# Summing gathered expert rows with TensorE instead of VectorE, and gathers released one by one, beside windowed attention

## The chip, the cores and the metric

The kernel runs on one core of a Trainium2 chip. The metric is the device time of one execution in microseconds.

## The reference

The input x has 4 x 1024 tokens of 256 numbers. The output is x plus attention of the layer norm of x, plus a mixture of experts of the same layer norm:

```python
xn = _layernorm(x)
# attention: 16 heads of 16, each query sees keys at most 128 away
attn = einsum('bhqd,bhkd->bhqk', q, k) / sqrt(16); attn = where(|i - j| > 128, -1e9, attn)
out  = einsum('bhqk,bhkd->bhqd', softmax(attn), v) -> (b, t, 256) @ w_proj.T
# experts: 64 experts, the 8 best of each token by sigmoid(xn @ router_w), weighted; and a shared one
routed = sum over the 8 chosen of weight_e * (silu(xn @ gate_e) * (xn @ up_e)) @ down_e
x = x + out + shared + routed
```

## The kernel before

The program has five stages: project (layer norm, q, k, v, router), route (which expert gets which tokens), experts (writes the result of each slot, a row of 256 floats, to the DRAM tensor expert_rows), attend and merge (output projection and the last add into res, which is stored). The change lies in attend alone.

attend works on 64 pairs of batch and head in NG = 16 groups of HG = 4 heads. A group has TT = 8 steps j, one for each block of 128 keys; a step goes over its four heads hh. TensorE runs, for each (j, hh): the key scores of this group (scores_k, L1232), a product that adds the window's masks (L1217), and the query scores of the group ahead (scores_q, L1224); between the two pairs of heads it does the values products of the step before (L1245). Blocks at the edge (steps 0 and 7) have 256 columns, the others 384. ScalarE takes the exponentials (L1340). VectorE takes, from each query score, the negative row maximum (maxima, L1397), which goes by a transpose on TensorE (turn_maxima, L1259), a copy (L1416) and DMAs on the SP queue (L1185) into two more rows of qk; the next group's key scores wait for it at step 0 and step 4. Outputs are turned by TensorE (turn_outputs, L1268) and normalised by VectorE (L1423, L1426).

Query scores and turned pieces share a ring of RING = 3 PSUM banks. Each use is an entry with a number in a fixed order (ahead_entry, turn_entry). s1_ready counts entries written by TensorE and s1_free entries read by VectorE; an entry waits until the one three before it has been read (reach with RING - 1). A wrong or late entry therefore holds up everything behind it on both engines, since each engine runs its instructions in program order.

Beside this, the routed rows are collected. Each token tile n (of 32) needs K = 8 rows for each token, one gather for each k: an indirect DMA issued by GpSimd (gather, L1495) into yg[:, h, k, :], where h = n mod 2. In group g the tiles 2g and 2g + 1 are summed. The gathers of a tile go one after the other, as soon as the half h of yg has been summed for the tile before:

```python
pool.wait_ge(y_added, i * 2 + (h - 1))
```

VectorE sums a tile in five parts (combine): rows 0-1 plus 4-5 and 2-3 plus 6-7 (512 columns each), rows 0-1 plus 2-3 (512), row 0 plus row 1 (256; L1435), and into res (256; L1451). The table SUMS places the parts behind maxima of certain (j, hh): tile 2g at (0, 1), (1, 0), (1, 2), (2, 0), (2, 2), tile 2g + 1 at (4, 1), (5, 1), (6, 0), (6, 2), (7, 1). SP loads q and k of later groups at the group's boundary and after step 4.

Of the kernel before, what the change touches and what calls it, by code (L numbers as in the profile page):

```python
# [35 lines left out]
ALU = mybir.AluOpType  # L36
# [978 lines left out]
def attend(nc, ctx, keep, onorm):  # L1015
# [16 lines left out]
    def sems(name, n):  # L1032
# [20 lines left out]

    S1, S2, OB = 0, 3, 6
    RING = 3

    va_const, ones_set, va_ready = sem("va_const"), sem("ones_set"), sem("va_ready")
    qk_in, nrow_in = [sems("qk_in_a", 2), sems("qk_in_b", 2)], sems("nrow_in", 2)
# [4 lines left out]
    idx_ready, pool_tick, y_in, y_summed, y_added = (  # L1063
        sem("idx_ready"), sem("pool_tick"), sems("y_in", 2), sem("y_summed"), sem("y_added"))

    def is_first(g):
        return isinstance(g, int) and g == 0
# [18 lines left out]


    NAHEAD = HG * TT
    PER_GROUP = NAHEAD + 4
    M_LATE, O_0, O_1, M_EARLY = range(4)  # L1090
    TURN_AT = 0, 2, 3, 5

    def base(g):
        return NAHEAD + 2 if is_first(g) else g * PER_GROUP + (2 * NAHEAD + 3 - PER_GROUP)

    def is_last(g):
        return isinstance(g, int) and g == NG - 1

    def ahead_entry(g, j, hh):


        if isinstance(g, int) and g < 0:
            return j * HG + hh
        turns = (3,) if is_first(g) else range(4)
        return base(g) + (j * HG + hh + sum(TURN_AT[k] < j for k in turns))

    def turn_entry(g, k):


        if isinstance(g, int) and g < 0:  # L1110
            return NAHEAD + k
        if is_first(g):
            return base(g) + HG * (TURN_AT[k] + 1)
        if is_last(g):
            return base(g) + k
        return base(g) + (HG * (TURN_AT[k] + 1) + k)

    assert PER_GROUP % RING == 0 and PER_GROUP % 2 == 0

    def like(g):  # L1120

# [11 lines left out]
    def key_back(j, hh):  # L1133
# [7 lines left out]

    SUMS = {(0, 1): (0, 0), (1, 0): (0, 1), (1, 2): (0, 2), (2, 0): (0, 3), (2, 2): (0, 4),
            (4, 1): (1, 0), (5, 1): (1, 1), (6, 0): (1, 2), (6, 2): (1, 3), (7, 1): (1, 4)}

    def one_by_one(engine, group):

# [17 lines left out]
    with nc.Block() as block:  # L1166
# [41 lines left out]
        def _(pe):  # L1208
# [53 lines left out]
            def turn_outputs(read, half, g, k):  # L1262
# [6 lines left out]
                                               oT[:, (HT * half + t) * P:(HT * half + t + 1) * P], ident[:, :])  # L1269
                last.then_inc(s1_ready, 1)  # L1270

            def before_values(g, j):

                pe.wait_ge(p_ready, g * (HG * TT) + HG * (j + 1))
                if j == 0:
                    pe.wait_ge(va_ready, g * 2 + 1)
                    reach(pe, o_read, g * 2 - 1)
                if j == 3:
                    reach(pe, o_read, g * 2)
                if j == HT:  # L1280
                    pe.wait_ge(va_ready, g * 2 + 2)
# [5 lines left out]
            def step(g, b, q, j):  # L1287
                ahead = q_ahead(g, j)
                if j == 0:
                    pe.wait_ge(nrow_in[0], g * (16 * HG) + 16 * HG)  # L1290
                if j == CUT - 1:
                    pe.wait_ge(nrow_in[1], g * (16 * HG) + 16 * HG)
                if ahead is not None:
                    i = ahead[1]
                    carry, qq = divmod(q + ahead[0], 2)
                    if i in (0, 3):
                        pe.wait_ge(qk_in[qq][i // 3], (b + carry) * (16 * LOADS) + 16 * LOADS)
                before = (g, j - 1) if j > 0 else (g - 1, TT - 1)
# [10 lines left out]
                if j == TURN_AT[M_LATE] and not is_first(g):  # L1309
                    turn_maxima(g * 2 + 2, 1, g, M_LATE)  # L1310
                if j == TURN_AT[O_0] and not is_first(g):
                    turn_outputs(g * 2 - 1, 0, g, O_0)
                if j == TURN_AT[O_1] and not is_first(g):
                    turn_outputs(g * 2, 1, g, O_1)
                if j == TURN_AT[M_EARLY] and not is_last(g):
# [12 lines left out]
            before_values(NG - 1, TT - 1)  # L1328
            values(TT - 1, 0)
            for half in range(2):  # L1330
                turn_outputs(NG * 2 - 1 + half, half, NG - 1, O_1 + 1 + half)

        @block.scalar
        def _(act):
# [43 lines left out]
        def _(dve):  # L1378
# [7 lines left out]
            def maxima(g, i, hh):  # L1386


                lo, hi = window(i)
                place = ahead_entry(like(g), i, hh)  # L1390
                dve.wait_ge(s1_ready, ahead_entry(g, i, hh) + 1)

                reach(dve, s1_free, ahead_entry(g, i, hh) - 1)
                dve.sem_inc(dve_tick, 1)

                side = 0 if i > 0 else P
                nc.vector.tensor_tensor_reduce(masked[:, place % 2, 0:(hi - lo) * P],  # L1397
                                               ring_bank(place)[:, 0:(hi - lo) * P],
                                               mask_q[:, side:side + (hi - lo) * P], -1.0, -NEG, ALU.add, ALU.min,
                                               accum_out=nmax[:, hh, i:i + 1]).then_inc(s1_free, 1)  # L1400
# [29 lines left out]
            def combine(g, h, part):  # L1430


                n = g * 2 + h
                def add(to, a, b):
                    nc.vector.tensor_tensor(to, a, b, ALU.add).then_inc(y_summed, 1)  # L1435

                if part == 0:
                    dve.wait_ge(y_in[h], g * (16 * K) + 16 * K)
                    add(yg[:, h, 0:2, :], yg[:, h, 0:2, :], yg[:, h, 4:6, :])
                elif part == 1:  # L1440
                    add(yg[:, h, 2:4, :], yg[:, h, 2:4, :], yg[:, h, 6:8, :])
                elif part == 2:
                    dve.wait_ge(y_summed, n * 4 + 2)
                    add(yg[:, h, 0:2, :], yg[:, h, 0:2, :], yg[:, h, 2:4, :])
                elif part == 3:
                    dve.wait_ge(y_summed, n * 4 + 3)
                    add(yg[:, h, 0, :], yg[:, h, 0, :], yg[:, h, 1, :])
                else:
                    dve.wait_ge(y_summed, n * 4 + 4)
                    r = res[:, bass.ds(n, 1), :].rearrange("p o c -> p (o c)")  # L1450
                    nc.vector.tensor_tensor(r, r, yg[:, h, 0, :], ALU.add).then_inc(y_added, 1)  # L1451

            def group(g):
                for j in range(TT):
                    for hh in range(HG):
                        if not is_last(g):
                            maxima(g, j, hh)
                        if (j, hh) in SUMS:
                            combine(g, *SUMS[j, hh])
                    if j == TURN_AT[M_LATE] and not is_first(g):  # L1460
                        copy_maxima(g, 1, g, M_LATE)
                    if j == TURN_AT[O_0] and not is_first(g):
                        normalise(g - 1, 0, g, O_0)
                    if j == TURN_AT[O_1] and not is_first(g):
# [3 lines left out]
                    if j == TURN_AT[M_EARLY] and not is_last(g):  # L1468
                        copy_maxima(g + 1, 0, g, M_EARLY)
                    if j == 7 and not is_last(g):  # L1470
                        split_maxima(g, 1)

# [6 lines left out]
            copy_maxima(0, 1, -1, 1)  # L1479
            one_by_one(dve, group)  # L1480
            for half in range(2):
                normalise(NG - 1, half, NG - 1, O_1 + 1 + half)

        @block.gpsimd
        def _(pool):
            def gather(i, h):
                if not is_first(i):
                    pool.wait_ge(y_added, i * 2 + (h - 1))
                    pool.sem_inc(pool_tick, 1)
                nc.gpsimd.tensor_copy(idx_ring[:, h, :].unsqueeze(1), idx8[:, bass.ds(i * 2 + h, 1), :]  # L1490
                                      ).then_inc(idx_ready, 1)
                pool.wait_ge(idx_ready, i * 2 + (h + 1))
                pool.sem_inc(pool_tick, 1)
                for k in range(K):
# [6 lines left out]
            pool.wait_ge(ones_set, 1)  # L1501
            pool.sem_inc(pool_tick, 1)
            gather(0, 1)
            with pool.Fori(1, NTILE // 2) as i:
                for h in range(2):
                    gather(i, h)

# [171 lines left out]
```

## Time and profile before

| | us |
|---|---|
| median of 3 runs | 1279.05 (1277.72 to 1279.88) |
| the profiled execution's own time | 1277.4 |
| its span | 1275.5 |
| TensorE matmul busy | 1165.5 |
| TensorE weight loads busy | 780.7 |
| VectorE busy | 886.1 |
| ScalarE busy | 587.5 |
| GpSimd busy | 643.1 |

Busy times are of the whole span. The span is the time from the first to the last instruction; the execution's own time includes what lies around it. attend occupies roughly the stretch from 823 to 1234 us, merge the rest. Shares of the whole span mix five stages, so the reading is done inside attend.

### The profile page before, as it was taken

The page shows a single profiled execution, that of the slowest core. Times are in us where ns is not written, and L with a number is a line of the kernel's source. Part 1 is how long each engine was busy: PE and PEld are TensorE (multiplying, and loading weights), DVE is VectorE, ACT ScalarE, POOL GpSimd, SP SyncE. Part 2 cuts the span into 40 slices and gives each one's busy share as a digit, 9 for nine tenths or more (in the row PEclk, how much of TensorE's full clock was granted, in tenths as well). Part 3 has the DMA queues.
Part 4 walks back from the last instruction along what each step waited for, and adds up shares of the span by engine and source line. Part 5 has one row for each costly group of instructions (what it writes and reads, how often), then busy time and mean ns, then how long its engine had stood idle before and what let it go on. Part 6 is the DMA issues. An engine that isn't in the chain of part 4 may idle for free. (4 is left out here: it accounts for less than half of the span.)

```text
span 1275.5 us, 34795 instructions
## 1 busy us (share of the span) xinstructions
PE 1165.5 (91%) x7400; PEld 780.7 (61%) x7401; DVE 886.1 (69%) x2898; ACT 587.5 (46%) x1547; POOL 643.1 (50%) x696
## 2 busy tenths in 40 slices
PE   5787769979999999999999998779999899999989
PEld 3444446658888888888888876524444444444447
DVE  5777769855555555555555554479999899999833
ACT  3444425633333333333333333316666666666553
POOL 1333413047655555555655554156677666676620
PEclk9998989989999999999999999959999999999999
DMA  8777731038877777777777799455766765665513
GB/s 262 183 177 189 182 86 26 1 85 265 247 219 231 227 228 231 234 219 229 223 224 236 230 169 149 119 132 143 165 155 148 161 150 139 163 162 141 131 55 121
DMA packets 150481, 217.97 MB, mean 171 GB/s; under 512 B 22817, under 2 KB 123169, under 8 KB 150434
## 3 DMA queue, kind: packets, MB, share of 16 engines
q1 hardware_dynamic: 121954, 130.59, 35.0%
q0 software_dynamic: 27648, 86.02, 29.4%
q10 hardware_dynamic: 832, 0.79, 0.2%
q8 instruction: 23, 0.38, 0.1%
q14 instruction: 24, 0.20, 0.0%
HBM read 247.46 MB, written 70.26 MB: 249 GB/s over the span
## 5 line engine op out<-in xcount | busy, mean ns | idle before, releaser
L871 POOL DMA_INDIRECT xb<-token_rows,idx_ring_x x320 | 303.2, 947 | 217.5 <-issue 119.9
L898 PE MATMUL psum<-wb,xTe 128*128 x1280 | 333.0, 383 | 0.9 <-ACT xTe L945 0.8
L1495 POOL DMA_INDIRECT yg<-expert_rows,idx_ring x256 | 254.8, 995 | 98.0 <-issue 71.2
L1340 ACT ACTIVATE pT<-psum 128x384 f32<-128x384 f32 (+1 forms) x512 | 217.9, 465 | 158.7 <-PE psum L1217 154.4
L1397 DVE CUSTOM_DVE_ANT_0 masked<-psum,mask_q 128x384 f32<-128x384 f32 (+1 forms) x512 | 248.0, 520 | 30.8 <-PE psum L1224 24.4
L898 PEld LDWEIGHTS psum<-wb,xTe 128*128 128x128 f32 x1280 | 219.3, 191 | 19.5 <-issue 1.4
L911 PE MATMUL psum<-wb,aT 128*128 x640 | 195.9, 388 | 2.1 <-issue 0.2
L945 ACT COPY xTe<-psum 128x256 f32<-128x256 f32 x320 | 119.1, 372 | 164.9 <-PE psum L890 162.1
L986 DVE COPY aT<-psum 128x128 f32<-128x128 f32 x320 | 93.1, 291 | 145.1 <-PE psum L904 144.8
L1224 PE MATMUL psum<-qk 96*128 96x384 bf16 (+1 forms) x512 | 166.8, 328 | 16.6 <-DMA qk<-k_parts 9.5
L1232 PE MATMUL psum<-qk 98*128 98x384 bf16 (+1 forms) x512 | 163.5, 321 | 15.3 <-DMA qk<-nmaxT 14.6
L953 ACT ACTIVATE gate<-psum 128x128 f32<-128x128 f32 x320 | 88.7, 277 | 181.4 <-PE psum L898 180.8
L993 DVE COPY ys<-psum 128x256 f32<-128x256 f32 x320 | 134.0, 419 | 37.4 <-DMA expert_rows<-ys 19.4
L977 DVE SCALAR_TENSOR_TENSOR a_sb<-gate,xb,psum 128x128 f32<-128x128 f32 x320 | 111.1, 347 | 59.7 <-issue 35.2
L1217 PE MATMUL psum<-consts_bf 128*128 128x256 bf16 (+1 forms) x512 | 134.5, 263 | 0.0
L890 PE MATMUL psum<-ident,xb 128*128 128x128 f32 x640 | 123.0, 274 | 6.7 <-DMA xb<-token_rows,idx_ring_x 6.7
L1245 PE MATMUL psum<-pT,va 128*32 128x256 f32 (+1 forms) x1792 | 123.2, 347 | 0.2 <-ACT pT L1340 0.2
L911 PEld LDWEIGHTS psum<-wb,aT 128*128 128x128 f32 x640 | 96.4, 190 | 30.4 <-issue 9.4
L890 PEld LDWEIGHTS psum<-ident,xb 128*128 128x128 f32 x640 | 90.4, 142 | 39.7 <-DMA xb<-token_rows,idx_ring_x 7.5
L1232 PEld LDWEIGHTS psum<-qk 98*128 98x128 bf16 x512 | 50.1, 98 | 84.0 <-ACT pT L1340 51.4
L904 PE MATMUL psum<-ident,a_sb 128*128 128x128 f32 x320 | 88.8, 277 | 5.5 <-DVE a_sb L977 4.5
L1224 PEld LDWEIGHTS psum<-qk 96*128 96x128 bf16 x512 | 51.0, 100 | 64.1 <-DVE nmax L1397 31.4
(140 smaller groups left out, 1294.3 us busy)
## 6 DMA issues: line engine op xcount, KB each, us to landing
wb<-in_w_exp SPq DMA_DIRECT2D x320, 384.0 KB
expert_rows<-ys SPq DMA_DIRECT2D x320, 128.0 KB
qk<-q_stacks SPq DMA_DIRECT2D x32, 384.0 KB
q_stacks<-parts SPq DMA_DIRECT2D x32, 192.0 KB, 2.8
qk<-k_parts SPq DMA_DIRECT2D x32, 192.0 KB
k_parts<-parts SPq DMA_DIRECT2D x28, 192.0 KB, 2.8
token_rows<-rows SPq DMA_DIRECT2D x8, 640.0 KB, 3.3
xb<-token_rows,idx_ring_x POOLq DMA_INDIRECT x320
```

Of the source, the lines that this page charges most:

```text
L871: nc.gpsimd.indirect_dma_start(out=xb[:, r, :], out_offset=None, in_=rows_d, in_offset=bass.IndirectOffsetOnAxis(ap=idx_ring[:, q, r:r + 1 ...
L890: last = nc.tensor.transpose(banks[PX + r % 2][:, h * P:(h + 1) * P], xb[:, r % XR, h * P:(h + 1) * P], ident[:, :])
L898: last = nc.tensor.matmul(banks[GU + r % 2][:, 0:2 * I], xT[:, r % 2, h, :], wb[:, bass.ds(at + h * 2 * I, 2 * I)], start=(h == 0), stop=( ...
L911: nc.tensor.matmul(banks[Y + r % 2][:, 0:D], aT[:, r % 2, :], wb[:, bass.ds(at + 4 * I, D)], start=True, stop=True).then_inc(y_ready, 1)
L993: nc.vector.tensor_copy(ys[:, r % YR, :], banks[Y + r % 2][:, 0:D]).then_inc(ys_ready, 1)
L1217: return nc.tensor.matmul(out, ident_b, mask, start=False, stop=True, skip_group_check=True)
L1224: nc.tensor.matmul(ring_bank(ahead_entry(like(g), i, hh))[:, 0:(hi - lo) * P], qk[0:KS, q, 0, hh, i * P:(i + 1) * P], qk[0:KS, q, 1, hh, l ...
L1232: nc.tensor.matmul(key_bank(j, hh)[:, 0:(hi - lo) * P], qk[0:KM, q, 1, hh, j * P:(j + 1) * P], qk[0:KM, q, 0, hh, lo * P:hi * P], start=Tr ...
L1245: last = nc.tensor.matmul(banks[OB + bank][32 * hh:32 * hh + 32, (a - HT * bank) * P:(b - HT * bank) * P], va[:, hh, j, :], pT[:, (j % 2) ...
L1340: nc.scalar.activation(pT[:, (j % 2) * HG + hh, 0:(hi - lo) * P], key_bank(j, hh)[:, 0:(hi - lo) * P], ACT.Exp).then_inc(p_ready, 1)
L1397: nc.vector.tensor_tensor_reduce(masked[:, place % 2, 0:(hi - lo) * P], ring_bank(place)[:, 0:(hi - lo) * P], mask_q[:, side:side + (hi - ...
L1495: nc.gpsimd.indirect_dma_start(out=yg[:, h, k, :], out_offset=None, in_=y_d, in_offset=bass.IndirectOffsetOnAxis(ap=idx_ring[:, h, k:k + 1 ...
```

## The change

VectorE now does one add for each tile (add_half): rows 0-3 plus rows 4-7, 1024 columns, at (1, 0) for tile 2g and at (5, 1) for tile 2g + 1. TensorE sums the four rows that are left by products with the identity that accumulate in a bank of the ring (sum_rows): S_0 after step 1 sums all four rows of tile 2g, S_1 after step 6 and S_2 after step 7 two rows each of tile 2g + 1. VectorE adds the bank into res (take_sum). The ring gets three more entries a group, so the numbering changes, and the last group's two output turns become END_0 and END_1. The parity of the scratch tile masked follows the head, not the entry. On GpSimd each gather waits for a key score: the eight gathers of tile 2g go with every second key score of the second half of group g - 1, those of tile 2g + 1 with the first half of group g. A tile's first gather waits for S_0 or S_2 of the group before instead of y_added.

```diff
-    PER_GROUP = NAHEAD + 4
-    M_LATE, O_0, O_1, M_EARLY = range(4)
-    TURN_AT = 0, 2, 3, 5
+    M_LATE, O_0, O_1, M_EARLY, S_0, S_1, S_2, END_0, END_1 = range(9)
+    EXTRA_AT = 0, 2, 3, 5, 1, 6, 7, TT, TT + 1
+    SUM_ROWS = {S_0: (0, 0, SUMMED), S_1: (1, 0, SUMMED // 2), S_2: (1, SUMMED // 2, SUMMED)}
+    PER_GROUP = NAHEAD + 7
...
-    SUMS = {(0, 1): (0, 0), (1, 0): (0, 1), (1, 2): (0, 2), (2, 0): (0, 3), (2, 2): (0, 4),
-            (4, 1): (1, 0), (5, 1): (1, 1), (6, 0): (1, 2), (6, 2): (1, 3), (7, 1): (1, 4)}
+    HALVES = {(1, 0): 0, (5, 1): 1}
...
+            def sum_rows(g, k):
+                h, a, b = SUM_ROWS[k]
+                pe.wait_ge(y_summed, g * 2 + (h + 1))
+                reach(pe, s1_free, turn_entry(g, k) - (RING - 1))
+                for r in range(a, b):
+                    last = nc.tensor.matmul(ring_bank(turn_entry(like(g), k))[:, 0:D], ident[:, :], yg[:, h, r, :],
+                                            start=(r == a), stop=(r == b - 1))
+                last.then_inc(s1_ready, 1)
...
+                for k in SUM_ROWS:
+                    if j == EXTRA_AT[k]:
+                        sum_rows(g, k)
...
+            def add_half(g, h):
+                dve.wait_ge(y_in[h], g * (16 * K) + 16 * K)
+                nc.vector.tensor_tensor(yg[:, h, 0:K // 2, :], yg[:, h, 0:K // 2, :], yg[:, h, K // 2:K, :], ALU.add
+                                        ).then_inc(y_summed, 1)
+
+            def take_sum(g, k):
+                h, a, b = SUM_ROWS[k]
+                dve.wait_ge(s1_ready, turn_entry(g, k) + 1)
+                if a > 0:
+                    dve.wait_ge(s1_free, turn_entry(g, k - 1) + 1)
+                r = res[:, bass.ds(g * 2 + h, 1), :].rearrange("p o c -> p (o c)")
+                nc.vector.tensor_tensor(r, r, ring_bank(turn_entry(like(g), k))[:, 0:D], ALU.add).then_inc(s1_free, 1)
...
+            PACE = HG * TT // (2 * K)
+
             def gather(i, h):
                 if not is_first(i):
-                    pool.wait_ge(y_added, i * 2 + (h - 1))
+                    pool.wait_ge(s1_ready, turn_entry(i - 1, (S_0, S_2)[h]) + 1)
                     pool.sem_inc(pool_tick, 1)
...
                 for k in range(K):
+                    if not (is_first(i) and h == 0):
+                        pool.wait_ge(s2_ready, i * (HG * TT) + ((h - 1) * K * PACE + k * PACE + 1))
+                        pool.sem_inc(pool_tick, 1)
                     nc.gpsimd.indirect_dma_start(
```

## Rows read from the trace of the kernel before

**Rows 1.** Busy time by windows: PE, PEld, DVE, ACT, POOL, granted clock, DMA share, GB/s.

```profile
1025.00:1050.00 25.00, 23.73 (x230) 11.66 (x230) 22.97 (x88) 16.05 (x44) 16.89 (x19) 1.00 0.65 151
```

**Rows 2.** Timeline of TensorE, first key scores of steps: start us, length us, what.

```profile
874.73 0.28 PE L1232 MATMUL psum<-qk 98*128 98x256 bf16 x1
...
994.08 0.28 PE L1232 MATMUL psum<-qk 98*128 98x256 bf16 x1 [0.96 <-DMA qk<-nmaxT]
...
1011.73 0.34 PE L1232 MATMUL psum<-qk 98*128 98x384 bf16 x1
...
1014.69 0.28 PE L1232 MATMUL psum<-qk 98*128 98x256 bf16 x1
...
1019.22 0.28 PE L1232 MATMUL psum<-qk 98*128 98x256 bf16 x1 [2.20 <-DMA qk<-nmaxT]
...
1156.30 0.34 PE L1232 MATMUL psum<-qk 98*128 98x384 bf16 x1
...
1159.27 0.28 PE L1232 MATMUL psum<-qk 98*128 98x256 bf16 x1
...
1212.51 0.28 PE L1232 MATMUL psum<-qk 98*128 98x256 bf16 x1
```

**Rows 3.** Timeline of TensorE, inside steps and at the ends of step 3.

```profile
996.14 0.34 PE L1232 MATMUL psum<-qk 98*128 98x384 bf16 x1
996.31 0.27 PE L1217 MATMUL psum<-consts_bf 128*128 128x256 bf16 x1
996.65 0.34 PE L1224 MATMUL psum<-qk 96*128 96x384 bf16 x1
...
1002.31 0.33 PE L1232 MATMUL psum<-qk 98*128 98x384 bf16 x1
...
1005.78 0.33 PE L1232 MATMUL psum<-qk 98*128 98x384 bf16 x1
...
1009.29 0.27 PE L1217 MATMUL psum<-consts_bf 128*128 128x256 bf16 x1
1009.40 0.33 PE L1224 MATMUL psum<-qk 96*128 96x384 bf16 x1
1009.65 0.42 PE L1245 MATMUL psum<-pT,va 128*32 128x128 f32 x8
```

**Rows 4.** Groups of TensorE by form, 875 to 1212 us: busy us, mean ns, idle before.

```profile
L1224 PE MATMUL psum<-qk 96*128 96x384 bf16 x336 | 111.0, 330 | 5.1 <-DVE nmax L1397 4.6
...
L1232 PE MATMUL psum<-qk 98*128 98x256 bf16 x112 | 31.1, 278 | 10.7 <-DMA qk<-nmaxT 10.7
```

**Rows 5.** Groups of VectorE by form, the same stretch.

```profile
L1435 DVE TENSOR_TENSOR yg<-yg 128x512 f32<-128x512 f32 x84 | 58.0, 690 | 2.7 <-DMA yg<-expert_rows,idx_ring 2.7
...
L1435 DVE TENSOR_TENSOR yg<-yg 128x256 f32<-128x256 f32 x28 | 11.8, 420 | 0.0
```

**Rows 6.** The chain that ended last, its end: start us, length us, what.

```profile
1270.11 0.22 PE psum L1543 x2
1270.33 2.61 PE psum L1557 x12
...
1272.96 0.42 DVE res L1574
```

**Rows 7.** Timeline, SP's queue: the DMAs of one group's maxima.

```profile
1012.61 2.68 SPq L1185 DMA_DIRECT2D qk<-nmaxT  x4
```

**Rows 8.** Timeline, the two late gathers: last issue, VectorE's add, TensorE behind it.

```profile
1184.46 1.04 POOL L1495 DMA_INDIRECT yg<-expert_rows,idx_ring  x1 [0.30 <-issue]
...
1189.72 0.69 DVE L1435 TENSOR_TENSOR yg<-yg 128x512 f32<-128x512 f32 x1 [2.42 <-DMA yg<-expert_rows,idx_ring]
...
1190.81 0.34 PE L1224 MATMUL psum<-qk 96*128 96x384 bf16 x1 [2.81 <-DVE nmax L1397]
...
1222.41 0.95 POOL L1495 DMA_INDIRECT yg<-expert_rows,idx_ring  x1 [0.30 <-issue]
...
1225.15 2.48 DVE L1435 TENSOR_TENSOR yg<-yg 128x512 f32<-128x512 f32 x4 [2.02 <-DMA yg<-expert_rows,idx_ring]
```

More of the change, by code:

```diff
@@ L1055, in attend @@
     RING = 3
+    SUMMED = K // 2
     va_const, ones_set, va_ready = sem("va_const"), sem("ones_set"), sem("va_ready")
@@ L1062, in attend @@
     dve_tick, pe_tick, mask_ready = sem("dve_tick"), sem("pe_tick"), sem("mask_ready")
[L1063 to L1064 removed]
+    idx_ready, pool_tick, y_in, y_summed = (
+        sem("idx_ready"), sem("pool_tick"), sems("y_in", 2), sem("y_summed"))
     def is_first(g):
@@ L1088, in attend, with extras, base @@
     NAHEAD = HG * TT
-    PER_GROUP = NAHEAD + 4
-    M_LATE, O_0, O_1, M_EARLY = range(4)
-    TURN_AT = 0, 2, 3, 5
-    def base(g):
-        return NAHEAD + 2 if is_first(g) else g * PER_GROUP + (2 * NAHEAD + 3 - PER_GROUP)
+    M_LATE, O_0, O_1, M_EARLY, S_0, S_1, S_2, END_0, END_1 = range(9)
+    EXTRA_AT = 0, 2, 3, 5, 1, 6, 7, TT, TT + 1
+    SUM_ROWS = {S_0: (0, 0, SUMMED), S_1: (1, 0, SUMMED // 2), S_2: (1, SUMMED // 2, SUMMED)}
+    PER_GROUP = NAHEAD + 7
     def is_last(g):
         return isinstance(g, int) and g == NG - 1
+    def extras(g):
+        have = range(9)
+        if not is_last(g):
+            have = have[:END_0]
+        some = [k for k in have if not (is_first(g) and k in (M_LATE, O_0, O_1)) and not (is_last(g) and k == M_EARLY)]
+        return sorted(some, key=lambda k: EXTRA_AT[k])
+    def base(g):
+        first = NAHEAD + 2
+        return first if is_first(g) else g * PER_GROUP + (first + NAHEAD + len(extras(0)) - PER_GROUP)
     def ahead_entry(g, j, hh):
@@ L1103, in ahead_entry @@
             return j * HG + hh
-        turns = (3,) if is_first(g) else range(4)
-        return base(g) + (j * HG + hh + sum(TURN_AT[k] < j for k in turns))
+        return base(g) + (j * HG + hh + sum(EXTRA_AT[k] < j for k in extras(g)))
     def turn_entry(g, k):
@@ L1111, in turn_entry @@
             return NAHEAD + k
[L1112 to L1118, printed above, removed]
+        scores = 0 if is_last(g) else HG * (EXTRA_AT[k] + 1)
+        return base(g) + (scores + extras(g).index(k))
+    assert PER_GROUP % RING == 0
     def like(g):
@@ L1308, in step @@
                         values(before[1], pair)
-                if j == TURN_AT[M_LATE] and not is_first(g):
+                if j == EXTRA_AT[M_LATE] and not is_first(g):
                     turn_maxima(g * 2 + 2, 1, g, M_LATE)
-                if j == TURN_AT[O_0] and not is_first(g):
+                if j == EXTRA_AT[O_0] and not is_first(g):
                     turn_outputs(g * 2 - 1, 0, g, O_0)
-                if j == TURN_AT[O_1] and not is_first(g):
+                if j == EXTRA_AT[O_1] and not is_first(g):
                     turn_outputs(g * 2, 1, g, O_1)
-                if j == TURN_AT[M_EARLY] and not is_last(g):
+                if j == EXTRA_AT[M_EARLY] and not is_last(g):
                     turn_maxima(g * 2 + 3, 0, g, M_EARLY)
+                for k in SUM_ROWS:
+                    if j == EXTRA_AT[k]:
+                        sum_rows(g, k)
             for i in range(TT):
@@ L1330, in _ @@
             for half in range(2):
-                turn_outputs(NG * 2 - 1 + half, half, NG - 1, O_1 + 1 + half)
+                turn_outputs(NG * 2 - 1 + half, half, NG - 1, END_0 + half)
         @block.scalar
@@ L1396, in maxima @@
                 side = 0 if i > 0 else P
-                nc.vector.tensor_tensor_reduce(masked[:, place % 2, 0:(hi - lo) * P],
+                nc.vector.tensor_tensor_reduce(masked[:, (i * HG + hh) % 2, 0:(hi - lo) * P],
                                                ring_bank(place)[:, 0:(hi - lo) * P],
@@ L1428, in normalise @@
                                         ALU.mult).then_inc(s1_free, 1)
[L1430 to L1451, printed above, removed]
+            def add_half(g, h):
[9 more added lines that the diff above has]
+                nc.vector.tensor_tensor(r, r, ring_bank(turn_entry(like(g), k))[:, 0:D], ALU.add).then_inc(s1_free, 1)
             def group(g):
@@ L1457, in group @@
                             maxima(g, j, hh)
-                        if (j, hh) in SUMS:
-                            combine(g, *SUMS[j, hh])
-                    if j == TURN_AT[M_LATE] and not is_first(g):
+                        if (j, hh) in HALVES:
+                            add_half(g, HALVES[j, hh])
+                    if j == EXTRA_AT[M_LATE] and not is_first(g):
                         copy_maxima(g, 1, g, M_LATE)
-                    if j == TURN_AT[O_0] and not is_first(g):
+                    if j == EXTRA_AT[O_0] and not is_first(g):
                         normalise(g - 1, 0, g, O_0)
-                    if j == TURN_AT[O_1] and not is_first(g):
+                    if j == EXTRA_AT[O_1] and not is_first(g):
                         normalise(g - 1, 1, g, O_1)
@@ L1467, in group @@
                         split_maxima(g, 0)
-                    if j == TURN_AT[M_EARLY] and not is_last(g):
+                    if j == EXTRA_AT[M_EARLY] and not is_last(g):
                         copy_maxima(g + 1, 0, g, M_EARLY)
+                    for k in SUM_ROWS:
+                        if j == EXTRA_AT[k]:
+                            take_sum(g, k)
                     if j == 7 and not is_last(g):
@@ L1481, in _ @@
             for half in range(2):
-                normalise(NG - 1, half, NG - 1, O_1 + 1 + half)
+                normalise(NG - 1, half, NG - 1, END_0 + half)
         @block.gpsimd
         def _(pool):
+            PACE = HG * TT // (2 * K)
             def gather(i, h):
                 if not is_first(i):
-                    pool.wait_ge(y_added, i * 2 + (h - 1))
+                    pool.wait_ge(s1_ready, turn_entry(i - 1, (S_0, S_2)[h]) + 1)
                     pool.sem_inc(pool_tick, 1)
@@ L1503, in _ @@
             gather(0, 1)
-            with pool.Fori(1, NTILE // 2) as i:
+            for h in range(2):
+                gather(1, h)
+            with pool.Fori(2, NTILE // 2) as i:
                 for h in range(2):
```

## The prediction

> **What bounds the kernel now.** I read the page first (its numbers stand in the table above), then busy time by windows, the groups by form over the steady part of attention, and TensorE's own timeline. Busy shares point two ways: in a 25 us window of attention VectorE is busy 23.0 us and TensorE's matmuls 23.7 us, while its weight loads are busy 11.7 us [rows 1]. Matmul ends are modelled and neighbours overlap, so busy time can't say who is the limit. Start-to-start times can. In one group TensorE begins step 6 at 1011.73 and step 7 at 1014.69; in another, 145 us later, step 6 at 1156.30 and step 7 at 1159.27: 2.96 and 2.97 us for step 6 [rows 2]. An engine that waits for others does not repeat to 0.01 us, and steps 2 to 6 do so in nearly all groups. Inside a step nothing is left either: a mask product starts 0.17 us after its key score and the query score 0.11 us after that [rows 3], which is how long their 384 and 256 columns stream.
>
> What TensorE waits for is small. Groups 1 to 14 take from 874.73 to 1212.51 us, 337.8 us or 24.13 us each [rows 2]. In about that window TensorE waited 10.7 us for the row of maxima to arrive by DMA, at the start of step 0, which is 0.76 us a group, and 5.1 us for VectorE, 2.8 us of it at one place (below) [rows 4]. A shorter wait hides in step 1: mask to query score took 0.34 us (996.31 to 996.65) where 0.11 does without a wait [rows 3], 0.2 us a group. So TensorE sets attention's time, and VectorE runs close behind it.
>
> **The change, part by part.** In every group it moves work from VectorE to TensorE and changes when the gathers go.
>
> *VectorE.* It loses, for each of two tiles a group, three adds of 512 columns (0.69 us), one of 256 in place (0.42) and one of the same size into res (0.42): 2 x 2.91 = 5.8 us [rows 5]. It gains two adds of 1024 columns and three of 256 out of PSUM. No add of 1024 occurs before; from 256 to 512 it rises by 0.27, so 0.69 + 2 x 0.27 = 1.23 us (bounds: 0.69, if no dearer than 512, and four times 0.42 = 1.68; I take the slope). The PSUM adds take 0.42 each, as the kernel's last add does [rows 6]. Sum 2 x 1.23 + 3 x 0.42 = 3.7 us, 2.1 us less a group. That is worth only what TensorE waits for VectorE, 0.2 us a group.
>
> *TensorE.* It gains for each group eight f32 products of 128x128 by 256 columns: four in S_0 (step 1), two in S_1 (step 6), two in S_2 (step 7). The nearest rows are the output projection's, the same shape and type: its last three tiles, six products, are 12 records in 2.61 us, 0.2175 a record and 0.435 a product [rows 6]. 8 x 0.435 = 3.48 us a group. Lower bound: a transpose by identity takes 0.11 us for 128 columns (two in 0.22 [rows 6]), so 256 columns at that price are 0.22 and the eight 1.74. I take 0.435, since these are ordinary accumulating products. Each of the three blocks also has a hand-over of about 0.1 us, as there is from a query score to the values product (0.25 us from 1009.40 to 1009.65, where 0.165 are columns [rows 3]): 0.3 us. In steps 1, 6 and 7 nothing covers any of it but the following.
>
> *What it hides.* The maxima's row is issued by DMA from 1012.61 on [rows 7]; TensorE needs it at the start of the next group's step 0 and waited 2.20 us there [rows 2]. Steps 6 and 7 lie between, and become 1.9 us longer, so nearly all of this wait goes: -0.76 us a group (bounds -0.76 and 0).
>
> *What a longer VectorE instruction holds up.* The ring of PSUM banks has three places, so an entry waits for the one three before it. In step 1 the first query score starts 0.29 us in, its maximum ends at about 1.15, the add of 1.23 at 2.4, the next maximum at 2.9. S_0 could start at 2.5 but needs that maximum's bank: 0.45 us late. In step 5 the same sum gives 0.2 us, at the first scores of step 6. Against this stand the 0.2 us of step 1, which came from the sum at (0, 1) that is gone. Together +0.45 a group (bounds 0 and 1.0, the latter if the add takes 1.68).
>
> *The gathers.* The last gather for tile 2g is now released by key score (7, 2) of the group before. From there to the add at (1, 0) pass: rest of step 7 with S_2 (half a step of 2.3, and 0.97, less the score's own time) 1.8, step 0 2.06 (994.08 to 996.14 [rows 2, 3]), 1.15 in step 1, together 5.0 us. It needs 0.2 to be let go, 1.0 to issue, and its landing. Two landings can be read where VectorE waited for one: 1.8 us after the issue's end with nothing beside it (1223.36 to 1225.15), and 4.2 us (1185.50 to 1189.72) with loads of qk beside it [rows 8]. Those loads start at the group's boundary, so they run beside this gather each time now. 3.0 to 5.4 us against 5.0: I take 0.2 us late on average (bounds 0 and 0.7). If VectorE waits there, the maxima queued behind the add wait, then S_0, then all of TensorE. On POOL, which runs in order, the eight gathers stand behind each other's waits; a release comes each half step, 1.1 to 1.5 us, and an issue takes about 1.25, so it keeps up. The other tile's last gather is released in step 3 and wanted in step 5, about 5 us after it lands. The load on SP is not moved past anything. Before, group 14 had such a late gather: VectorE stood 2.42 us and TensorE 2.81 [rows 8]; I count -2.8 us once for it. In the prologue the second tile's gathers leave the DMA to the first rows of maxima: -0.5 us (bounds 0 and 1).
>
> **Sum.** A full group 3.48 + 0.3 - 0.76 + 0.45 + 0.2 = 3.67, times 14 = 51.4. Group 0 had no wait at its end (874.73 stands without one [rows 2]): 3.48 + 0.3 + 0.45 = 4.2. Group 15 has no query scores and VectorE stands idle, but TensorE does not: 3.48 + 0.3 = 3.8. 51.4 + 4.2 + 3.8 - 2.8 - 0.5 = 56.1 us. The profiled execution took 1277.4 us (span 1275.5), so 1333.5; it lies 1.65 us under the median of 1279.05, so against that **1335**.
>
> The Trainium skill (Perfetto Trace Analysis, Identifying the Most-Contended Engine) speaks for the change: it calls matmul busy time a poor measure and wants the busy share of weight loads for TensorE and plain occupancy for VectorE, and the highest of them optimised first. By it TensorE stands at 0.47 and VectorE at 0.92 here, and time would follow VectorE down, to about 1245. The start-to-start rows don't agree with that.
>
> **Rivals.**
> *VectorE is the limit* (not slower). If a group follows VectorE's work it falls by 2.1 us: 16 x 2.1 = 34, to 1245. For it: busy 0.92. Against: step 6 repeats to 0.01 us, and step 3, the one with no sum at all, takes 3.47 us (1002.31 to 1005.78 [rows 3]), longer than step 6 with two. It decides only if TensorE has 3.8 us of idle time a group; I count 1.0. Chance 0.05.
> *Gathers late.* If the gather before the boundary needs 1.5 to 2 us more than the slower landing seen (POOL behind, DMA shared), VectorE stands at (1, 0) in each group: 15 x 1.7 = 25 more, 1360. For it: the landing of 4.2 us. Against: three waits in 32 tiles before. Chance 0.12.
> *Half-price sums.* If a product by identity costs as a transpose, 16 x 1.74 = 28 less, 1307. Against: the projection's rows. Chance 0.06.
>
> **How the numbers follow.** Forecast 0.77 with a range of its own of 1322 to 1348: lower with no bank and no gather term (15 x 0.65 = 10 less), higher with 1.0 and 0.7 for them (15 x 1.05 = 16 more, of which I keep most). Reaching over part of the late gathers, and leaving out half price and VectorE, the range is 1314 to 1354. Under 0.2% no change can be told here. Slower 0.94, within 0.2% 0.02, faster 0.04.
>
> **What would show it.** In the profile after: 256 records of the sums 0.2175 us apart; a group period near 27.8 us, made of a step 1 of about 4.9, a step 6 of 3.9 and a step 7 of 3.2 us, with steps 2 to 4 as before; VectorE busy about 0.76; the wait for the maxima's row nearly gone; VectorE's wait for yg at most some tenths of a us a group. Wrong would be a period of 24.1 us or less, records under 0.2 us apart, or waits of over 1 us for yg in most groups.

## The result: slower by 5 per cent, and the profile after

The changed kernel takes 1344.94 us (median of 9 runs, 1343.57 to 1354.41), the kernel before 1279.37 (median of 10). The ratio is 1.053, with a 95% interval of 1.0505 to 1.0552. The forecast was slower, 1335 us in a range of 1314 to 1354. The profiled execution took 1341.8 us with a span of 1338.8, so 64.4 us more than the one before (1277.4), where 56.1 were predicted.

In the changed kernel the key scores are L1239, the mask product L1224, the query scores L1231, the values L1252, the sums' products L1286, maxima L1418, add_half L1455, take_sum L1466 and the gathers L1521. Busy time by windows, the stretch that answers to [rows 1] (PE, PEld, DVE, ACT, POOL, clock, DMA):

```profile
1025.00:1050.00 25.00, 23.87 (x214) 12.94 (x212) 18.50 (x71) 13.69 (x36) 14.22 (x17) 1.00 0.42 120
```

VectorE fell from 22.97 to 18.50 us of 25 and TensorE's busy time hardly moved, yet everything takes longer: TensorE got more to do and was already full. A window of 25 us isn't a whole number of groups, so here are groups 1 to 14 whole, first of the kernel before, then of the changed one:

```profile
874.73:1212.51 337.78, 321.29 (x3057) 157.56 (x3053) 309.47 (x1179) 217.60 (x589) 229.24 (x253) 0.99 0.63 151
```

```profile
878.45:1274.97 396.52, 373.84 (x3278) 199.80 (x3276) 296.92 (x1106) 219.62 (x588) 235.92 (x253) 1.00 0.51 129
```

TensorE's matmuls rise from 22.9 to 26.7 us a group, VectorE's busy time falls from 22.1 to 21.2. The timeline of TensorE shows the steps of one group, as [rows 2] and [rows 3] did (start us, length us):

```profile
991.97 0.28 PE L1239 MATMUL psum<-qk 98*128 98x256 bf16 x1
...
993.60 0.22 PE L1224 MATMUL psum<-consts_bf 128*128 128x128 bf16 x1
993.95 0.28 PE L1231 MATMUL psum<-qk 96*128 96x256 bf16 x1
994.45 0.22 PE L1266 MATMUL psum<-consts_bf,nmax_b 128*24 128x128 bf16 x1 [0.21 <-issue]
994.59 0.34 PE L1239 MATMUL psum<-qk 98*128 98x384 bf16 x1
...
997.70 1.99 PE L1286 MATMUL psum<-yg,ident 128*128 128x256 f32 x8 [0.49 <-DVE nmax L1418]
999.53 0.33 PE L1239 MATMUL psum<-qk 98*128 98x384 bf16 x1
...
1012.24 0.34 PE L1239 MATMUL psum<-qk 98*128 98x384 bf16 x1
...
1013.13 0.34 PE L1231 MATMUL psum<-qk 96*128 96x384 bf16 x1 [0.45 <-DVE nmax L1418]
...
1015.79 1.13 PE L1286 MATMUL psum<-yg,ident 128*128 128x256 f32 x4
1016.76 0.27 PE L1239 MATMUL psum<-qk 98*128 98x256 bf16 x1
...
1019.97 0.28 PE L1239 MATMUL psum<-qk 98*128 98x256 bf16 x1
```

Step 0 lasts 2.62 us (991.97 to 994.59), where it was 2.06; step 1 4.94 (to 999.53), where it was 2.68 (from 996.14 [rows 3] to the line below); step 6 4.52 (1012.24 to 1016.76), where it was 2.96; step 7 3.21 (to 1019.97), and no wait for the maxima's row ends it. The eight records of S_0 start at 997.70 and the next key score 1.83 us later, the four of S_1 take 0.97 with their hand-over. The end of step 1 in the kernel before:

```profile
998.82 0.33 PE L1232 MATMUL psum<-qk 98*128 98x384 bf16 x1
```

Over all of attend's full groups, their first and the next after the last:

```profile
878.45 0.27 PE L1239 MATMUL psum<-qk 98*128 98x256 bf16 x1
...
1274.97 0.28 PE L1239 MATMUL psum<-qk 98*128 98x256 bf16 x1
```

396.52 us for groups 1 to 14, 28.32 a group for 24.13 before [rows 2]: 58.7 of the 64.4 us. Averaged over these groups, by the starts of the steps in the same timeline, step 0 is 0.48 us longer, step 1 2.25, step 6 1.52, step 7 0.14, and steps 2 and 3 0.20 shorter together. The wait rows of TensorE over that stretch name VectorE alone, and no DMA:

```profile
PE psum L1286 <- DVE nmax L1418: 11.9, 14, 2.2
PE psum L1231 <- DVE nmax L1418: 6.5, 16, 0.5
PE psum L1266 <- DVE nmax L1418: 2.4, 11, 0.2
PE psum L1266 <- issue: 0.5, 3, 0.2
```

On VectorE's side, by form, the adds cost what was reckoned: 1.224 us for 1024 columns (1.23 predicted), 0.422 out of PSUM, and a wait for yg of 3.0 us in all (0.2 a group, but it stands in four groups only, 2.2 us of it in groups 7 and 14):

```profile
L1455 DVE TENSOR_TENSOR yg<-yg 128x1024 f32<-128x1024 f32 x28 | 34.3, 1224 | 4.2 <-DMA yg<-expert_rows,idx_ring 3.0 <-issue 1.1
L1466 DVE TENSOR_TENSOR res<-res,psum 128x256 f32 x41 | 17.3, 422 | 38.0 <-PE psum L1286 38.0
```

### The profile page after: what moved, and what is told of

Its sections match the earlier page's. It is cut to its first block and busy times, and to the rows that moved or that the text cites. A ratio compares the mean times of both kernels' runs of the same rounds, so it can differ in the third digit from the quotient of the medians.

```text
span 1338.8 us, 35728 instructions
## 1 busy us (share of the span) xinstructions
PE 1223.9 (91%) x7656; PEld 826.8 (62%) x7657; DVE 869.4 (65%) x2818; ACT 590.0 (44%) x1547; POOL 650.7 (49%) x696
## 5 line engine op out<-in xcount | busy, mean ns | idle before, releaser
L1521 POOL DMA_INDIRECT yg<-expert_rows,idx_ring x256 | 261.4, 1021 | 184.1 <-PE psum L1224 150.7
L1418 DVE CUSTOM_DVE_ANT_0 masked<-psum,mask_q 128x384 f32<-128x384 f32 (+1 forms) x512 | 246.8, 521 | 61.7 <-PE psum L1231 47.8
L1231 PE MATMUL psum<-qk 96*128 96x384 bf16 (+1 forms) x512 | 165.5, 326 | 19.7 <-DMA qk<-k_parts 10.0
L1239 PE MATMUL psum<-qk 98*128 98x384 bf16 (+1 forms) x512 | 162.1, 319 | 3.6 <-DMA qk<-nmaxT 3.6
L1224 PE MATMUL psum<-consts_bf 128*128 128x256 bf16 (+1 forms) x512 | 133.5, 261 | 0.0
L1252 PE MATMUL psum<-pT,va 128*32 128x256 f32 (+1 forms) x1792 | 122.9, 346 | 0.0
L1231 PEld LDWEIGHTS psum<-qk 96*128 96x128 bf16 x512 | 50.7, 99 | 65.2 <-DVE nmax L1418 30.7
L1239 PEld LDWEIGHTS psum<-qk 98*128 98x128 bf16 x512 | 49.9, 98 | 63.6 <-ACT pT L1361 46.1
```

The costliest lines, as they stand in the source:

```text
L1224: return nc.tensor.matmul(out, ident_b, mask, start=False, stop=True, skip_group_check=True)
L1231: nc.tensor.matmul(ring_bank(ahead_entry(like(g), i, hh))[:, 0:(hi - lo) * P], qk[0:KS, q, 0, hh, i * P:(i + 1) * P], qk[0:KS, q, 1, hh, l ...
L1239: nc.tensor.matmul(key_bank(j, hh)[:, 0:(hi - lo) * P], qk[0:KM, q, 1, hh, j * P:(j + 1) * P], qk[0:KM, q, 0, hh, lo * P:hi * P], start=Tr ...
L1252: last = nc.tensor.matmul(banks[OB + bank][32 * hh:32 * hh + 32, (a - HT * bank) * P:(b - HT * bank) * P], va[:, hh, j, :], pT[:, (j % 2) ...
L1418: nc.vector.tensor_tensor_reduce(masked[:, (i * HG + hh) % 2, 0:(hi - lo) * P], ring_bank(place)[:, 0:(hi - lo) * P], mask_q[:, side:side ...
L1521: nc.gpsimd.indirect_dma_start(out=yg[:, h, k, :], out_offset=None, in_=y_d, in_offset=bass.IndirectOffsetOnAxis(ap=idx_ring[:, h, k:k + 1 ...
```

## The experiments

Twelve runs. Ratios are to the kernel before on the same chip; "groups 1 to 14" is the time from the first key score of group 1 to that of group 15 in each run's own trace (337.8 us before, 396.5 after).

| run | ratio, 95% interval | groups 1 to 14, us |
|---|---|---|
| the change | 1.053 (1.0505 to 1.0552) | 396.5 |
| e1 no pace | 1.046 (1.0440 to 1.0485) | 390.9 |
| e2 before, paced | 1.015 (1.0121 to 1.0182) | 357.3 |
| e3 three products of eight | 1.033 (1.0302 to 1.0350) | 378.5 |
| e4 split add | 1.052 (1.0482 to 1.0553) | 393.9 |
| e5 before, paced earlier | 0.9995 (0.9968 to 1.0023) | 342.1 |
| e6 the same, VectorE's loop unrolled | 1.024 (1.016 to 1.032) | 371.2 |
| e7 split of maxima first | 1.050 (1.043 to 1.057) | 399.9 |
| e8 before, sums later | 0.9973 (0.9943 to 1.0004) | 335.1 |
| e9 no pace, split of maxima first | 1.041 (1.0377 to 1.0442) | 382.4 |
| e10 before, adds of one column | 0.989 (0.9856 to 0.9918) | 321.1 |
| e11 e8 again | 0.9969 (0.9954 to 0.9985) | 335.2 |
| e12 the change again | 1.051 (1.0475 to 1.0545) | 396.4 |

**Is VectorE the limit before?** e10 leaves out the sum of the gathered rows but for one column; the rest stays.

```diff
+                    to, a, b = (t[..., 0:1] for t in (to, a, b))
                     nc.vector.tensor_tensor(to, a, b, ALU.add).then_inc(y_summed, 1)
...
-                    nc.vector.tensor_tensor(r, r, yg[:, h, 0, :], ALU.add).then_inc(y_added, 1)
+                    nc.vector.tensor_tensor(r[:, 0:1], r[:, 0:1], yg[:, h, 0, 0:1], ALU.add).then_inc(y_added, 1)
```

> The kernel before with VectorE's five adds of each tile cut to one column each; the sum of the gathered rows is left out but for that column, all waits, gathers and the TensorE work stay. VectorE loses some 5 us a group. Theory (TensorE sets the time): only VectorE's small waits go, and the wait for the maxima's row stays or grows: 0.3 to 1 us a group, ratio 0.985 to 0.997. Rival (VectorE sets the time and the change only moved the limit): 3 us or more a group, ratio 0.96 or under.

Its groups 1 to 14 by window, and the first key scores of groups 1 and 15:

```profile
880.83:1201.91 321.08, 315.80 (x3053) 157.27 (x3053) 260.05 (x1173) 216.83 (x588) 217.53 (x252) 1.00 0.63 159
```

```profile
880.83 0.28 PE L1232 MATMUL psum<-qk 98*128 98x256 bf16 x1 [0.87 <-DMA qk<-nmaxT]
...
1201.91 0.28 PE L1232 MATMUL psum<-qk 98*128 98x256 bf16 x1
```

VectorE is busy 260.1 us for 309.5 before, 18.6 a group for 22.1: 3.5 us freed, where the change frees 0.9 in the same measure. The kernel gains 1.1 per cent: 321.1 for 337.8 us, 1.2 a group. Of these 16.7 us 4.5 are group 14's late gather (its steps 1 and 2, 6.12 and 4.28 us before, 2.45 and 3.41 here), and 7.1 are step 7, since the wait for the maxima's row fell from 10.7 to 4.1 us, where it was expected to stay or grow. The theory holds: TensorE sets the time, and this much relief for VectorE, far more than the change brings, was worth no more than this.

**What do the products cost?** e3 runs only the first product of each block; the other rows of the sum are left out.

```diff
-                for r in range(a, b):
+                for r in range(a, a + 1):
                     last = nc.tensor.matmul(..., ident[:, :], yg[:, h, r, :],
-                                            start=(r == a), stop=(r == b - 1))
+                                            start=True, stop=True)
```

> The changed kernel with only the first product of each of S_0, S_1, S_2 (three in place of eight a group); the other rows of the sum are left out. All waits, entries, adds and gathers stay. Theory (the products' streaming time is the cost): 5 x 0.435 x 16 = 35 us less than the changed kernel, 1308 to 1312 us, still some 30 over the kernel before, which is hand-overs and waits for VectorE. Rival (the new waits between the engines are the cost, the products are cheap or hidden): at most 8 us less, 1337 or more. Rival (half-price products): 17 us less, 1328.

```profile
1002.02 0.34 PE L1239 MATMUL psum<-qk 98*128 98x384 bf16 x1
...
1005.57 0.70 PE L1286 MATMUL psum<-yg,ident 128*128 128x256 f32 x2
1006.11 0.27 PE L1239 MATMUL psum<-qk 98*128 98x256 bf16 x1
...
1008.36 0.70 PE L1286 MATMUL psum<-yg,ident 128*128 128x256 f32 x2
1008.89 0.27 PE L1239 MATMUL psum<-qk 98*128 98x256 bf16 x1
```

Step 6 is 4.09 us (1002.02 to 1006.11), 0.43 less for one product less, and step 7 2.78, again 0.43 less. That is the full price, and the half-price rival is out. The total fell by 2.0 per cent of the kernel before (1.053 to 1.033), some 26 us, and not by 35: where three products went in step 1, the step fell by 0.83 us on average and not 1.30, and in three groups (1, 7 and 14) step 2 grew to 5.9, 4.9 and 5.6 us. VectorE's waits for yg rose from 3.0 us in four groups to 9.5 in eleven. The likely reading is that TensorE came sooner to the place where the gather must have landed.

**Does the pace cost?** e1 takes the release by key scores out of the changed kernel; e2 puts it into the kernel before, with tile 2g's adds one step later.

```diff
# e1, out of the changed kernel; e2, into the kernel before
-                    if not (is_first(i) and h == 0):
-                        pool.wait_ge(s2_ready, i * (HG * TT) + ((h - 1) * K * PACE + k * PACE + 1))
-                        pool.sem_inc(pool_tick, 1)
# e2 also
-    SUMS = {(0, 1): (0, 0), (1, 0): (0, 1), (1, 2): (0, 2), (2, 0): (0, 3), (2, 2): (0, 4),
+    SUMS = {(1, 0): (0, 0), (1, 2): (0, 1), (2, 0): (0, 2), (2, 2): (0, 3), (3, 1): (0, 4),
```

> The changed kernel without the release by key scores: a tile's gathers go one after the other once S_0 or S_2 of the group before is done. Theory (TensorE sets attention's time, the pace is nearly free): 1339 to 1346 us, against 1345 with the pace, since VectorE's few waits for yg (3 us) go and the wait for the maxima's row stays covered by the longer steps 6 and 7. Rival (the pace costs, since each gather stands behind its own wait and lands late): 15 us or more less, 1330 or under.

> The kernel before with the pace alone; the five adds of tile 2g moved one step later, to (1, 0), (1, 2), (2, 0), (2, 2) and (3, 1), so that its last gather has time to land. Theory: the wait for the maxima's row (10.7 us in groups 1 to 14) shrinks, as the DMA is less crowded, and the late gather of group 14 goes: 1279 becomes 1266 to 1276 us. Rival (the pace is what costs): VectorE waits for yg in each group and the time rises to 1290 or more.

The pace costs in both. e1 took 1334.9 us, beside 1276.0 of the kernel before: under its theory's 1339 to 1346 and over its rival's 1330. e2 came out as its rival had it (1297.7, where 1290 or more was named). Without the pace the changed kernel is at 1.046; the interval lies wholly under that of the change (it overlaps the one of the later repeat, e12, by 0.001). Step 1 is 4.94 us on average, where it was 5.29, and VectorE no longer waits for yg. The kernel before with the pace and the later adds is 1.5 per cent slower. The waits of VectorE in e2, groups 1 to 14:

```profile
DVE yg L1435 <- DMA yg<-expert_rows,idx_ring: 23.2, 26, 4.7
DVE masked L1397 <- issue: 7.6, 14, 0.6
```

Step 2 took 4.9 us (median) where it was 3.43 (3.69 with this order of the adds, as e5 and e8 show below), step 7 was 2.26 in every group (no wait for the maxima's row at all), and step 0 2.62. It looked as if the pace cleared the DMA for the maxima and paid for it with a late gather. e5 tests this: the same, each gather released one step earlier. e8 is the control, the later adds without any pace.

```diff
# e5
-                    if not (is_first(i) and h == 0):
-                        pool.wait_ge(s2_ready, i * (HG * TT) + ((h - 1) * K * PACE + k * PACE + 1))
+                    ahead = (h - 1) * K * PACE + k * PACE + 1 - HG
+                    if not (is_first(i) and ahead <= 0):
+                        pool.wait_ge(s2_ready, i * (HG * TT) + ahead)
```

> The kernel before with the pace and the later sums of the run before paced, but each gather released one step (four key scores) earlier. Theory (the pace costs only by the gather that lands late: VectorE stands for yg in step 1, and step 2 takes 4.9 us for 3.43): step 2 goes back to about 3.5 us, 14 times some 1.5 to 2 us come back, ratio to the kernel before 0.990 to 1.000. Rival (the paced gathers cost in another way, for instance by crossing the loads of qk or by GpSimd's waits): ratio stays over 1.008.

> The kernel before with only the adds of tile 2g moved one step later, to (1, 0), (1, 2), (2, 0), (2, 2), (3, 1), and no pace: the control for the paced runs. Theory (TensorE has no slack in steps 2 and 3, VectorE is close behind): within 3 us of the kernel before, with the late gather of group 14 and the wait for the maxima's row much as they were. Rival (the moved adds, not the pace, lengthened the paced run): ratio 1.008 or more.

e5 came back to 0.9995, with only two waits for yg left (5.6 us, in groups 7 and 14), and e8, without any pace, has the same two (5.7 us). So of e2's price the late gathers were the larger part. But with the pace the maxima's row is waited for again in e5, 9.9 us from 880 to 1200 us, and its groups 1 to 14 take 7.0 us more than e8's. So it isn't shown that the pace clears the DMA; e5 speaks against it. e8 was a surprise: moving the adds alone took that wait down to 1.6 us in the same stretch:

```profile
PE psum L1232 <- DMA qk<-nmaxT: 1.6, 5, 0.6
```

Step 0 grew to 2.39 us on average meanwhile. Why the row lands earlier when the adds, and with them the next gathers, come half a group step later isn't settled; that it meets fewer gathers in the DMA is only argued. e11 is e8 again.

> The kernel before with only the adds of tile 2g one step later, once more, with more rounds, since its first ratio, 0.9973, left no difference possible. Theory: the wait for the maxima's row is traded for a later step 0, a small gain stays: 0.996 to 0.999. Rival: 1.000 within 0.1 per cent.

0.9969, interval 0.9954 to 0.9985: this version is 0.3 per cent faster than the kernel before, a small difference, but its interval leaves out 1.

**What stretches steps 0, 1 and 6?** e4 cuts the long add in two; e7 and e9 split the late maxima before S_2 is taken; e6 unrolls VectorE's loop in e5.

```diff
# e4
-    HALVES = {(1, 0): 0, (5, 1): 1}
+    HALVES = {(1, 0): (0, 0), (1, 1): (0, 1), (4, 3): (1, 0), (5, 1): (1, 1)}
# e7, e9 (VectorE's order at the end of step 7)
+                    if j == 7 and not is_last(g):
+                        split_maxima(g, 1)
                     for k in SUM_ROWS:
                         if j == EXTRA_AT[k]:
                             take_sum(g, k)
-                    if j == 7 and not is_last(g):
-                        split_maxima(g, 1)
# e6, VectorE's loop over groups 1 to 14
-        with engine.Fori(1, NG - 1) as g:
-            group(g)
+        with engine.Fori(0, NG // 2 - 1) as b:
+            for q in range(2):
+                group(b * 2 + (q + 1))
```

> The changed kernel with VectorE's add of 1024 columns cut into two of 512, behind (1, 0) and (1, 1) for tile 2g and behind (4, 3) and (5, 1) for tile 2g + 1. VectorE's work is the same or slightly more. Theory (one long VectorE instruction holds up the ring of three banks, about 0.5 us in step 1 and 0.5 us in step 6): 10 to 16 us less, 1329 to 1335 us. Rival (the ring is not what stretches those steps): within 4 us of 1345.

Missed: the time can't be told from the change's 1.053. Step 6 fell by 0.30 us (4.18 on average), step 5 rose by 0.11, step 1 stayed at 5.30. TensorE's wait in front of S_0 only changed its name:

```profile
PE psum L1286 <- DVE yg L1457: 12.1, 14, 2.3
```

In step 6 the long instruction was part of the obstacle; in step 1 cutting it changes nothing. That it is there the sum itself, which S_0 needs as soon as the scores are through, is the likely reading.

> The changed kernel with VectorE splitting the late maxima before it takes S_2, in place of after. The split (0.36 us) then runs while TensorE still sums. Theory (step 0 is stretched by VectorE coming late to its first maxima: S_2, split, turn of the loop one after the other): step 0 falls from 2.62 us by about 0.3, 3 to 5 us less than the changed kernel, ratio 1.049 to 1.051. Rival (VectorE's lateness is the loop's turn alone and hides the rest): 1.053 as before.

> The changed kernel without the pace and with the late maxima split before S_2 is taken. Split first alone took step 0 from 2.62 to 2.07 us, but step 1 grew by 0.65, and I put that down to gathers which no longer had the time that the stall in step 0 gave them. Theory: without the pace the gathers land early, so step 0 is 2.07 and step 1 stays at 4.94 us as without the pace: 14 x 0.55 = 8 us less than the unpaced run, ratio 1.038 to 1.042. Rival (step 1 grows for another reason, VectorE's own backlog): step 1 over 5.3 us and a ratio of 1.046 or more.

VectorE at a group's end in the changed kernel, which explains step 0:

```profile
992.17 0.42 DVE L1466 TENSOR_TENSOR res<-res,psum 128x256 f32 x1 [0.74 <-PE psum L1286]
992.51 0.18 DVE L1429 CAST nmax_b<-nmax 128x12 bf16<-128x12 f32 x1
992.72 0.17 DVE L1431 TENSOR_TENSOR nmax_b<-nmax,nmax_b 128x12 bf16<-128x12 f32 x1
993.46 0.42 DVE L1418 CUSTOM_DVE_ANT_0 masked<-psum,mask_q 128x256 f32<-128x256 f32 x1 [0.56 <-issue]
```

It waits for S_2, takes it, splits, turns its loop (0.56 us without work), and only then reads the first score of step 0, 1.5 us after that step began. With the split first, step 0 is 2.07 us on average in both runs; one of e7, from its first key score to that of step 1:

```profile
992.77 0.27 PE L1239 MATMUL psum<-qk 98*128 98x256 bf16 x1
...
994.84 0.34 PE L1239 MATMUL psum<-qk 98*128 98x384 bf16 x1
```

In e7, though, step 1 grew from 5.29 to 6.02 on average and ate all of it. VectorE waits 11.2 us for yg over the 14 groups, where it was 3.0; one add has 0.29 us of wait ahead of it and S_0 stands 0.83 us behind that:

```profile
996.57 1.23 DVE L1455 TENSOR_TENSOR yg<-yg 128x1024 f32<-128x1024 f32 x1 [0.29 <-DMA yg<-expert_rows,idx_ring]
...
998.32 2.00 PE L1286 MATMUL psum<-yg,ident 128*128 128x256 f32 x8 [0.83 <-DVE nmax L1418]
```

In e9, without the pace, both gains stand: step 0 2.07, step 1 4.95, groups 1 to 14 in 382.4 us, 1.041, inside what was expected. So the stall in step 0 had been giving the paced gather its time.

> The same with VectorE's loop over groups unrolled by two, so that its turn of the loop (0.56 us without work between the last maxima of step 7 and the first of step 0) comes in every other group only. Theory (step 0 takes 2.62 us in place of 2.06 because VectorE is late by this turn, once no wait for the maxima's row hides it): step 0 is near 2.1 us in every other group, 3 to 4 us less than the run beside it. Rival (step 0 is long for another reason): no difference beyond 1 us.

Failed. Step 0 is 5.4 to 8.1 us in every other group and 2.06 to 2.25 in the rest. But in e5 it is 2.05 or 2.06 in nine groups of 14 already, so there was little to gain, and e6 can't tell what the loop's turn costs in the changed kernel. VectorE, by form, stands 31.6 us ahead of maxima for nothing that the profile shows, where it was 1.7 us in e5:

```profile
L1404 DVE CUSTOM_DVE_ANT_0 masked<-psum,mask_q 128x256 f32<-128x256 f32 x111 | 42.8, 421 | 34.3 <-issue 31.6 <-PE psum L1231 2.3
```

> The changed kernel itself, on the same chip as the other three, as their neighbour: 1.050 to 1.056, with a step 1 of 5.1 us and a step 0 of 2.6.

1.051, with step 1 at 5.27 and step 0 at 2.63 on average, so the numbers of the change's trace are no chance of one execution. Group 14 alone differs by more: its step 1 takes 8.11 us, where it was 6.58.

## Why the prediction was right, and where its sum was off

*What bounds the kernel*: right, by e10. The repetition of step lengths to 0.01 us was the sign to trust; busy shares of 0.92 for VectorE pointed the other way. The Trainium skill's rule that was weighed (Perfetto Trace Analysis, Identifying the Most-Contended Engine), read by the busy share of weight loads as the prediction read it, would have had VectorE relieved first and, by the prediction's estimate, the time fall to 1245. The Trainium skill also asks there for the share of peak arithmetic (MFU), which wasn't worked out here. The result is 1345, and e10 measures what VectorE's relief is worth. The measurement decides against that reading.

*The products*: right to the hundredth in steps 6 and 7, 0.43 us each (e3); with its hand-over a block of two carries 0.95 to 0.97 us. In step 1 three products less gave 0.83 us and not 1.30, so there a part of them fills a wait.

*VectorE's instructions*: right, 1.22 and 0.42 us. Its busy time fell by 0.9 us a group and not by 2.1, though. The profile's spans overlap where instructions follow closely (above, 0.42 us from 992.17 and the next from 992.51); whether this makes the difference wasn't worked out, and the sum doesn't use it.

*What it hides, the -0.76 us a group*: this step failed in its size. The wait for the maxima's row did go, all of it. But in the same place VectorE had been catching up. Without that wait it comes late to step 0, behind S_2, the split and its loop's turn, and step 0 takes 2.62 for 2.06 us. e7 and e9 show it by the order alone: with the split ahead of S_2 step 0 is 2.07 us. The trace of before had the sign: groups 13 and 14, which began without a wait, had a step 0 of 2.5 us. In group 13 VectorE reads its first score 1.4 us into the step:

```profile
1161.56 0.28 PE L1232 MATMUL psum<-qk 98*128 98x256 bf16 x1
...
1162.94 0.42 DVE L1397 CUSTOM_DVE_ANT_0 masked<-psum,mask_q 128x256 f32<-128x256 f32 x1 [0.56 <-issue]
...
1164.07 0.34 PE L1232 MATMUL psum<-qk 98*128 98x384 bf16 x1
```

Of 0.76 us a group 0.2 to 0.3 remained.

*What a longer VectorE instruction holds up, +0.45 net*: mis-sized. In step 1 it is 0.49 (997.70), as worked out; in step 6 0.45 in the one wait and 0.59 in the step's length beyond the price of S_1 (4.52 less 2.96 less 0.97), where 0.2 was put. e4 gives half of it back (0.30) by cutting the long add in two, and step 5 takes 0.11 of that.

*The gathers, +0.2*: the sum of the waits is right (3.0 us in 14 groups), but its price to TensorE was larger, 0.35 us a group by e1 (5.29 less 4.94), 4.8 us in all. Nearly half of this, 2.3 us, lies in groups 7 and 14, behind two pauses of GpSimd (last section). For another order of the adds the upper bound of 0.7 would have been too low: e2's step 2 took 1.2 us over e8's at the median.

*Group 14's late gather, -2.8 once*: near, but not for the reason given. It had cost 4.3 us (steps 1 and 2 of group 14 against the usual 2.68 and 3.43), and it didn't go: in the changed kernel group 14's step 1 is still 1.6 us over e1's and group 7's 0.7. Net that is -2.0; in e12, where they are 3.2 and 0.4, about -0.7.

*The prologue, -0.5*: not seen. Group 0's first key score comes at 851.69 us, where it was 851.26.

*The sum*: 4.19 us a group measured, 3.47 predicted (48.6 over 14), so 10.1 us short. The step lengths that the prediction named add up to 26.9 us a group and not to the 27.8 it gave. Its sum started from a mean of 24.13 that held group 14's stall and other small waits, which the terms then took away only in part, and its step 6 of 3.9 leaves out the 0.2 that it had itself put there. Against the named steps (2.06, 4.9, 3.43, 3.47, 2.89, 3.06, 3.9, 3.2) the miss is larger and lies where the points above put it: step 0 0.57, step 1 0.4, step 6 0.58, less 0.14 in steps 2 and 3, which got shorter because adds left them. So a second error in the starting value hid part of the first, and that the total came within 8.3 us (64.4 for 56.1) is in part luck. Group 0 added 3.3 us where 4.2 were put, and group 15's steps up to the start of its last 1.8 where 3.8 were put for the whole group, S_2 included; its step 2 fell from 3.58 to 2.72 us. With 0.4 for the prologue and 58.7 for groups 1 to 14 that makes 64.3; what follows the last step's start, S_2 and merge, is 1.0 shorter, and the time outside the span 1.1 longer.

## What to carry to other kernels

Before moving work between two busy engines, measure start to start which of them repeats exactly: that one is full, and work moved to it is paid for, as in steps 6 and 7 to the hundredth. A wait that disappears is worth its length only if the engine beside it doesn't need the same time to catch up; look at a stretch of the trace where the wait happens to be missing. And pacing a transfer by progress moves its landing toward its deadline: each speed-up elsewhere (e3, e7) then turns into a wait for it.

## What the runs showed that was not expected

With VectorE's loop unrolled by two (e6) it stood 4.5 to 6.0 us at each of the loop's six turns, where the turn of the short loop shows 0.56 us. The queue that the profile calls instruction moved more, too:

```profile
q14 instruction: 24, 0.20, 0.0%
```

that was the kernel before (packets, MB); this is e6:

```profile
q14 instruction: 56, 0.46, 0.1%
```

That instructions are fetched again in each turn would fit both, but isn't shown.

GpSimd's issue of a gather takes 0.95 us when none of VectorE's adds runs (the median of 192 in the changed kernel's trace from 875 us on). It takes longer when it starts while the add of 1024 columns runs: 27 issues, 0.98 to 1.98 us, each the longer the more of the add was left. The 13 that were under way when an add began kept to 0.94 to 0.99. One that started 0.40 us into the add from 1011.38 to 1012.60:

```profile
1011.38 1.22 DVE L1455 TENSOR_TENSOR yg<-yg 128x1024 f32<-128x1024 f32 x1
...
1011.78 1.65 POOL L1521 DMA_INDIRECT yg<-expert_rows,idx_ring  x1 [0.40 <-PE psum L1224]
```

And in the unpaced kernels (before, e1, e8 to e11) two gathers of attend, the same two by their number in the program and 112 apart, each have 2.22 us of idle ahead of them, which in the kernel before made group 14's gather late:

```profile
1176.95 0.94 POOL L1495 DMA_INDIRECT yg<-expert_rows,idx_ring  x1 [2.22 <-issue]
```

The release of the gathers doesn't cover it. In the changed kernel the same two have 3.0 us ahead of them, where the gather in their place in the other groups has 0.3 to 0.6:

```profile
1039.87 1.37 POOL L1521 DMA_INDIRECT yg<-expert_rows,idx_ring  x1 [3.04 <-PE psum L1224]
```

The last gather of the tile then starts with its group (0.01 us after the first key score), where in the other groups it starts 0.82 us ahead. These are the tiles of groups 7 and 14. In e2, e5, e8 and e11 these groups have by far the longest step 2 (6.2 to 10.5 us), and in e12 group 14's step 1 takes 8.1. Why GpSimd pauses isn't shown.
